# Deformable convolution: the offsets spread over the partitions by a DMA out of device memory instead of by selection matmuls

## The chip, the cores and the metric

One Trainium2 chip, all 8 NeuronCores. Each core computes one half of the output channels of one image (4 images, 2 halves of 64 channels); the cores do not talk to each other. The metric is the device time of the slowest core in microseconds.

## The reference

The input is x of shape (4, 128, 128, 128): image, channel, row, column. First the last 32x32 patch of each image goes through up to four rounds of a small attention across the images (with a test that stops it). Then comes the block in which the change lies:

```
xd      = relu(group_norm(conv1x1(x, w1)))            # 32 channels
offset  = conv3x3(xd, w_off)                          # 18 channels: (dy, dx) for each of 9 taps
for each tap k = (ky, kx) and pixel (y, x):
    sample xd at (y + ky + dy_k, x + kx + dx_k)       # bilinear: four neighbours, weights from the fractions
out1    = sum over taps of w_def[k] @ sample_k        # 32 channels
out     = relu(group_norm(conv1x1(out1 + xd, w3))) + x
```

## The kernel before

The kernel runs in stages. Stage one (`phase1`, until about 157 us) streams the whole image through TensorE for the 1x1 convolution, runs the patch attention beside it and ends with the first group norm. Stage two (`phase2`, about 157 to 495 us) is the deformable convolution and the output. A third stage is a fallback for offsets of more than one pixel and is not entered.

Stage two walks the 128 rows of the image in 8 chunks (`CHUNKS`) of 16 rows. The bilinear sampling is done as matrix products. The 128 columns of the image are cut into four strips (quadrants `q`) of 32 columns, the 32 source columns of a strip lie on 32 partitions, and four quadrants fill the 128 partitions. For each tap, each partition needs the weight max(0, 1 - |px - column|), where px is the x position that the tap samples for each of the strip's output pixels. So the offsets of a tap, which the 3x3 convolution leaves on two partitions of each quadrant (one for dx, one for dy), must be spread over all 32 partitions of the quadrant. How that is done is what changes.

The work is counted in slots: slot s is tap s mod 9 of chunk s div 9, 72 slots in all. For each slot, before the change:

- TensorE (`offsets(s)`, L1040 and L1042) multiplies a bf16 selection matrix `sel` of 128x128 with the tables `pxd` and `pyd`. One product (`ps_d`) is the distance px - column on every partition, the other (`ps_y`) the dy on every partition. So that the bf16 products are exact to fp32, x36 (the convolution's result) is cut into three bf16 parts (`cuts`, by GpSimd, or by VectorE for the first chunk), and small DMAs (`place_cuts`, L848) place them in `pxd` and `pyd`, four each for every chunk.
- ScalarE makes `away` = |ps_d| (L947), `ydown` = a copy of ps_y (L952) and `ady` = |ps_y| (L953).
- VectorE makes `hat` = min(away, 1) - 1 (L1114, the function `triangle`), GpSimd its negative `hatp` (L900), and VectorE the three weight planes (`weigh`, L1122, L1124, L1130).

Three slots make a set (one ky of one chunk). A set is sampled in two steps n (48 in all): TensorE multiplies the strips, transposed (`xT`), with the planes (`sample(n)`, L1078, 112 matmuls of 32x32), ScalarE copies the result out of PSUM (`keep`, L959), and TensorE multiplies it with the weights w_def (`add_taps`, L1052) into `ps_sum`. VectorE may run up to three sets ahead of TensorE (`PLANE_SETS`). Beside it, `fill` makes the 3x3 convolution of the chunk after next and the last 1x1 convolution of the chunk before (`ps_side`, L1018 to L1033).

Every engine's order is written out by hand, and semaphores tie the engines together. SyncE (SP) issues the DMAs in one fixed order: the normalised image `xd_padded` is stored to device memory (L854), and for each chunk come the position tables, the three shifted copies of the image for the convolution (`load_shifted`, L826), eight strip loads (`load_strips`, L837) and the core's part of x for the residual (`xres`, L866). After the last chunk there are a second group norm and 18 output stores.

## Time and profile before

| | us |
|---|---|
| median of 3 runs (500.79 to 501.56) | 501.2 |
| the profiled execution, its own time | 496.69 |
| span of its slowest core (core 4), first to last instruction | 495.0 |
| spans of the eight cores | 485.5 to 495.0 |
| busy in the span: TensorE matmul, VectorE, ScalarE, GpSimd | 392.2, 317.8, 210.6, 120.8 |
| packets of DMA, bytes | 60919, 61.51 MB |

The profile gives each engine's busy time in that one execution, its waits with what ended them, and every DMA packet. A TensorE that is busy for nearly all of a stretch bounds it; its granted clock is given as a share of 2.4 GHz (0.50 is 1.2 GHz). "DMA share" is the mean busy share of the core's 16 DMA engines, with the GB/s that they moved beside it. A DMA is worked off in packets, one for each contiguous row; a few packets of 4 bytes, one at the end of each share of it, count it as done on its semaphore.

### The profile page before, as it was taken

What the parts mean: (1) busy time and instruction counts of PE and PEld (TensorE: products, weight loads), DVE (VectorE), ACT (ScalarE), POOL (GpSimd) and SP (SyncE); (2) the same over time, 40 slices, a digit from 0 to 9 for tenths busy, and PEclk for the clock granted to TensorE, in tenths of its full rate; (3) what the DMA queues carried; (4) which work ended last, traced back from release to release, by engine and by line L of the source; (5) the groups of instructions that cost most, each with busy time, mean ns of one, the idle gap of its engine ahead of it and who ended that gap; (6) DMA issues with size and microseconds to landing.
All of it is one profiled execution on the core that took longest, in us unless ns stands there. A gap on an engine that the chain in (4) does not pass through costs nothing.

```text
span 495.0 us, 19096 instructions; the slowest of 8 cores (485.5 to 495.0 us)
## 1 busy us (share of the span) xinstructions
PE 392.2 (79%) x8520; PEld 270.0 (55%) x8520; DVE 317.8 (64%) x588; ACT 210.6 (43%) x426; POOL 120.8 (24%) x128
## 2 busy tenths in 40 slices
PE   0767969697626159899999999999999999999600
PEld 0223534344212015578778778778788788888500
DVE  0224737384574468879588788697697696971281
ACT  1300403131204054456556565556465565752181
POOL 5000000501200025244153263162262342420000
PEclk9995989998867658899999999999999999999955
DMA  8996999989600760552704406307108012000056
GB/s 208 304 311 220 272 348 261 331 267 320 214 1 1 177 130 5 110 114 53 131 3 90 93 6 118 63 12 131 44 19 161 7 29 61 5 5 3 1 143 200
DMA packets 60919, 61.51 MB, mean 124 GB/s; under 512 B 34032, under 2 KB 49456, under 8 KB 60320
## 3 DMA queue, kind: packets, MB, share of 16 engines
q1 hardware_dynamic: 59792, 56.97, 44.5%
q0 software_dynamic: 464, 2.79, 1.5%
q8 instruction: 68, 1.11, 1.0%
q10 hardware_dynamic: 576, 0.48, 0.4%
q14 instruction: 19, 0.16, 0.1%
HBM read 51.33 MB, written 6.46 MB: 117 GB/s over the span
## 4 chain that ended last, share of the span: by engine, by line
PE 49%; DVE 6%; SPq 4%; issue 3%; DMA 1%; POOL 1%; ACT 1%; DVEq 0%; POOLq 0%; ACTq 0%
PE ps_v L1078 21%; PE ps_sum L1052 13%; PE ps_side L1031 5%; PE ps_d L1040 4%; SPq L848 3%; PE ps_side L1018 3%; PE ps_y L1042 3%; DVE h_all L1214 2%; SPq L854 1%; DMA pyd<-cuts 1%; DVE planes L1124 1%; PE ps_side L1033 1%; DVE hat L1114 1%; DMA pxd<-cuts 0%; DVE xres L1160 0%
## 5 line engine op out<-in xcount | busy, mean ns | idle before, releaser
L1078 PE MATMUL ps_v<-planes,xT 32*32 32x252 f32 (+5 forms) x5376 | 124.1, 304 | 1.2 <-issue 1.2
L900 POOL TENSOR_SCALAR hatp<-hat 128x512 f32<-128x512 f32 x72 | 67.9, 943 | 200.3 <-DVE hat L1114 193.8
L1078 PEld LDWEIGHTS ps_v<-planes,xT 32*32 32x32 f32 x5376 | 97.3, 105 | 30.1 <-issue 11.3
L1052 PEld LDWEIGHTS ps_sum<-vs,wbd 128*128 128x128 f32 x576 | 78.0, 191 | 8.2 <-issue 0.8
L947 ACT ACTIVATE away<-ps_d 128x512 f32<-128x512 f32 x72 | 43.4, 602 | 88.3 <-PE ps_d L1040 88.3
L1114 DVE TENSOR_SCALAR hat<-away 128x512 f32<-128x512 f32 x72 | 41.2, 572 | 59.5 <-ACT away L947 59.5
L1052 PE MATMUL ps_sum<-vs,wbd 128*128 128x140 f32 (+2 forms) x576 | 78.4, 286 | 1.2 <-issue 0.5
L1130 DVE SCALAR_TENSOR_TENSOR planes<-ydown,hat 128x512 f32<-128x512 f32 x72 | 65.3, 908 | 0.8 <-ACT ady L953 0.6
L1124 DVE SCALAR_TENSOR_TENSOR planes<-ady,hat 128x512 f32<-128x512 f32 x72 | 55.2, 767 | 0.0
L1122 DVE SCALAR_TENSOR_TENSOR planes<-ydown,hatp 128x512 f32<-128x512 f32 x72 | 49.5, 687 | 0.5 <-POOL hatp L900 0.5
L959 ACT ACTIVATE vs<-ps_v 128x504 f32<-128x504 f32 (+1 forms) x96 | 42.8, 513 | 9.4 <-PE ps_v L1078 9.4
L952 ACT ACTIVATE ydown<-ps_y 128x512 f32<-128x512 f32 x72 | 43.0, 597 | 4.9 <-DVE planes L1122 4.5
L406 PE MATMUL ps_y<-xr,w_in 128*32 128x480 f32 x256 | 41.3, 677 | 4.3 <-issue 2.9
L953 ACT ACTIVATE ady<-ps_y 128x512 f32<-128x512 f32 x72 | 43.6, 606 | 0.0
L1040 PE MATMUL ps_d<-pxd,sel 128*128 128x512 bf16 x72 | 28.9, 402 | 15.9 <-DMA pxd<-cuts 13.2
L530 DVE BATCH_NORM_STATS2 y2stat<-ps_y 128x6 f32<-128x480 f32 x32 | 21.1, 658 | 21.2 <-PE ps_y L406 20.8
L1042 PE MATMUL ps_y<-pyd,sel 128*128 128x512 bf16 x72 | 28.5, 396 | 3.6 <-ACT ady L953 3.6
L425 PE MATMUL ps_k<-patch,proj 128*32 128x512 f32 x32 | 16.8, 650 | 15.8 <-DMA others<-in_patches 15.8
L1031 PE MATMUL ps_side<-sums,w3r 128*64 128x112 f32 x256 | 25.8, 265 | 1.6 <-DVE sums L1148 0.9
L318 POOL COPY shifted<-xres 32x2286 f32<-32x2286 f32 (+1 forms) x3 | 6.3, 2086 | 84.6 <-ACT xres L341 84.5
L1018 PE MATMUL ps_side<-shifted,w 96*32 96x448 f32 x192 | 23.6, 587 | 3.1 <-ACT shifted L967 3.1
L341 ACT ACTIVATE xres<-ps_y 128x256 f32<-128x256 f32 x16 | 6.2, 385 | 42.9 <-PE ps_y L415 42.9
(217 smaller groups left out, 457.8 us busy)
## 6 DMA issues: line engine op xcount, KB each, us to landing
xr<-in_x SPq DMA_DIRECT2D x16, 1920.0 KB, 14.5
shifted<-xd_padded SPq DMA_DIRECT2D x21, 320.0 KB, 5.6
xres<-in_xown SPq DMA_DIRECT2D x16, 256.0 KB, 4.2
out<-h_all SPq DMA_DIRECT2D x14, 256.0 KB, 4.1
xw<-xd_padded SPq DMA_DIRECT2D x28, 80.0 KB, 3.7
xd_padded<-xres SPq DMA_DIRECT2D x4, 520.0 KB, 7.2
others<-in_patches SPq DMA_DIRECT2D x1, 1536.0 KB, 14.0
h_all<-in_sel POOLq DMA_DIRECT2D x1, 1152.0 KB, 8.5
```

Source lines behind the costliest of these rows:

```text
L900: in_turn(nc.gpsimd.tensor_scalar(hatp[:, s % 2, :], hat[:, s % 2, :], -1.0, 1.0, ALU.mult, ALU.mult), hatp_ready, s + 1)
L947: nc.scalar.activation(away[:, s % 2, :], ps_d[:, :], ACT.Abs).then_inc(away_ready, 1)
L953: nc.scalar.activation(ady[:, s % 2, :], ps_y[:, :], ACT.Abs).then_inc(y_ready, 1)
L1031: nc.tensor.matmul(target[:, :, STRIDE * q:STRIDE * q + STRIDE], w3[:, q, :], sums[:, GROUP * b * STRIDE:GROUP * (b + 1) * STRIDE], start= ...
L1040: nc.tensor.matmul(ps_d[:, :], sel2[:, 0, k, :], pxd[:, t % 2, :], start=True, stop=True).then_inc(d_filled, 1)
L1042: nc.tensor.matmul(ps_y[:, :], sel2[:, 1, k, :], pyd[:, t % 2, :], start=True, stop=True).then_inc(y_filled, 1)
L1052: mm = nc.tensor.matmul(ps_sum[:, SUM_AT[g]:SUM_AT[g + 1]], wbd[:, TURN[g], K * ky + kx, :], vs[:, V_AT[g] + kx * WIDTHS[g]:V_AT[g] + (kx ...
L1078: mm = nc.tensor.matmul(out[IC * quad:IC * quad + IC], xT[part, t % 2, at + r * WINDOW:at + (r + 1) * WINDOW], moving, start=(r == i0 + ky ...
L1114: nc.vector.tensor_scalar(hat[:, s % 2, :], away[:, s % 2, :], 1.0, -1.0, ALU.min, ALU.add).then_inc(hat_ready, 1)
L1122: nc.vector.scalar_tensor_tensor(target, ydown[:, s % 2, :], 0.0, hatp[:, s % 2, :], ALU.max, ALU.mult).then_inc(planes_ready, 1)
L1124: nc.vector.scalar_tensor_tensor(target, ady[:, s % 2, :], -1.0, hat[:, s % 2, :], ALU.add, ALU.mult)
L1130: nc.vector.scalar_tensor_tensor(target, ydown[:, s % 2, :], 0.0, hat[:, s % 2, :], ALU.min, ALU.mult)
```

## The change

The table of offsets goes to device memory and comes back spread. GpSimd (VectorE for the first chunk) adds the constant columns to x36 (`moved`, one addition in place of four operations), and one DMA stores the 128x512 result as `positions` in device memory. For each slot one DMA (`load_positions`) then loads `pos`: in each quadrant the tap's two rows (dx and dy, which now lie side by side, 4096 bytes together) are read 32 times, once for each of the quadrant's partitions. There are four buffers (`POS`), and load s waits for the planes of slot s - 4. The selection matmuls, `sel`, `pxd`, `pyd`, `ydown` and the bf16 parts are gone. ScalarE makes `away` = |pos + steps| with a bias for each partition, `ady`, and now also `hat` = relu(1 - away); GpSimd makes the negative `hatn`; VectorE keeps the three planes. SP issues the loads slot by slot and the other loads between them.

```diff
+        def load_positions(eng, s):
+            if s >= POS:
+                eng.wait_ge(planes_ready, s - POS + 1)
+            t, k = divmod(s, TAPS)
+            rows = positions[t % 2, 2 * k:2 * k + 1, 0:1]
+            spread = bass.AP(tensor=rows.tensor, offset=rows.offset, ap=[[WINDOW * BANK, 4], [0, WINDOW], [1, 2 * BANK]])
+            eng.dma_start(pos[:, s % POS, :, :].rearrange("p n w -> p (n w)"), spread).then_inc(pos_loaded[s % POS], 16)
...
-                place_cuts(0)
-                sp.wait_ge(xd_stored, 16 * QUARTERS)
-                load_shifted(1)
-                load_strips(1)
-                for t in range(LAST):
-                    place_cuts(t + 1)
...
+                for s in range(ON_ACT, SLOTS):
+                    if s == FIRST_STORED:
+                        sp.wait_ge(xd_stored, 16 * QUARTERS)
+                        load_shifted(1)
+                        load_strips(1)
+                    for t in range(CHUNKS):
+                        if t >= 2 and s == TAPS * t - SHIFTED_BEFORE:
+                            load_shifted(t)
+                        if t >= 2 and s == TAPS * t - STRIPS_BEFORE:
+                            load_strips(t)
+                        if t and s == TAPS * t - STORE_BEFORE:
+                            sp.wait_ge(moved_ready, t + 1)
+                            sp.dma_start(positions[t % 2], moved[:, :]).then_inc(pos_stored, 16)
+                        if s == max(TAPS * t + OWN_AT, FIRST_STORED + 1):
+                            load_own(t)
+                    t = s // TAPS
+                    sp.wait_ge(pos_stored, 16 * (t + 1))
+                    load_positions(sp, s)
...
                 def distance(s):
-                    act.wait_ge(d_filled, s + 1)
+                    act.wait_ge(pos_loaded[s % POS], 16 * (s // POS + 1))
                     at_least(act, hat_ready, s - 1)
-                    nc.scalar.activation(away[:, s % 2, :], ps_d[:, :], ACT.Abs).then_inc(away_ready, 1)
+                    nc.scalar.activation(away[:, s % 2, :], pos[:, s % POS, 0, :], ACT.Abs, bias=steps[:, s % K:s % K + 1]).then_inc(away_ready, 1)
+                def triangle(s):
+                    act.wait_ge(away_ready, s + 1)
+                    at_least(act, hatn_ready, s - 1)
+                    at_least(act, planes_ready, s - 1)
+                    nc.scalar.activation(hat[:, s % 2, :], away[:, s % 2, :], ACT.Relu, bias=1.0, scale=-1.0).then_inc(hat_ready, 1)
...
-                def offsets(s):
-                    t, k = divmod(s, TAPS)
-                    pe.wait_ge(px_loaded, 16 * PLACED * (t + 1))
-                    at_least(pe, away_ready, s)
-                    nc.tensor.matmul(ps_d[:, :], sel2[:, 0, k, :], pxd[:, t % 2, :], start=True, stop=True).then_inc(d_filled, 1)
-                    at_least(pe, y_ready, s)
-                    nc.tensor.matmul(ps_y[:, :], sel2[:, 1, k, :], pyd[:, t % 2, :], start=True, stop=True).then_inc(y_filled, 1)
...
-                def triangle(s):
-                    dve.wait_ge(away_ready, s + 1)
-                    at_least(dve, hatp_ready, s - 1)
-                    at_least(dve, planes_ready, s - 1)
-                    nc.vector.tensor_scalar(hat[:, s % 2, :], away[:, s % 2, :], 1.0, -1.0, ALU.min, ALU.add).then_inc(hat_ready, 1)
```

On TensorE, in the second set of the first chunk, before: the end of one sampling step, two pairs of selection matmuls (L1040, L1042) around `add_taps` (L1052), and the next sampling step (L1078).

```order
L1040 MATMUL ps_d<-pxd,sel 128x512 [waits away_ready,px_loaded]
L1042 MATMUL ps_y<-pyd,sel 128x512 [waits y_ready2]
L1052 MATMUL ps_sum<-vs,wbd 128x168 [waits v_kept]
L1052 MATMUL ps_sum<-vs,wbd 128x168 x2
L1052 MATMUL ps_sum<-vs,wbd 128x140 x3
L1040 MATMUL ps_d<-pxd,sel 128x512 [waits away_ready,px_loaded]
L1042 MATMUL ps_y<-pyd,sel 128x512 [waits y_ready2]
L1078 MATMUL ps_v<-planes,xT 32x3x28 [waits v_kept,turned,planes_ready]
```

The same engine after the change, a step of a later set: `add_taps` (now L1043) stands directly ahead of the sampling (now L1069).

```order
L1043 MATMUL ps_sum<-vs,wbd 128x140 [waits v_kept]
L1043 MATMUL ps_sum<-vs,wbd 128x140 x2
L1043 MATMUL ps_sum<-vs,wbd 128x64 x3
L1069 MATMUL ps_v<-planes,xT 32x3x28 [waits v_kept,turned,planes_ready]
L1069 MATMUL ps_v<-planes,xT 32x3x28 x3
```

All 144 selection matmuls are gone from this engine, and nothing is added to it.

On SP, one chunk in the middle of stage two, before: the DMAs that place the parts, then the shifted copies and the strips (eight, of which two stand here).

```order
L848 DMA pxd<-cuts 27x1x512 [waits y_filled,cut_step]
L848 DMA pxd<-cuts 27x1x512 x3
L848 DMA pyd<-cuts 27x1x512 x4
L826 DMA shifted<-xd_padded 32x20x128 [waits side_filled]
L826 DMA shifted<-xd_padded 32x20x128 x2
L837 DMA xw<-xd_padded 32x20x32 [waits sums_ready2]
L837 DMA xw<-xd_padded 32x8x32
```

The same engine after: the strip loads' end, position loads (L814) with the core's part of x and the shifted copies between them, the store of the next table (L865), and again position loads.

```order
L841 DMA xw<-xd_padded 32x8x32
L814 DMA pos<-positions 128x1x1024 [waits planes_ready,pos_stored] x3
L846 DMA xres<-in_xown 64x1024 x2
L814 DMA pos<-positions 128x1x1024 [waits planes_ready,pos_stored]
L830 DMA shifted<-xd_padded 32x20x128 [waits side_filled]
L830 DMA shifted<-xd_padded 32x20x128 x2
L814 DMA pos<-positions 128x1x1024 [waits planes_ready,pos_stored] x3
L865 DMA positions<-moved 128x512 [waits moved_ready]
L814 DMA pos<-positions 128x1x1024 [waits planes_ready,pos_stored] x2
```

Eight small DMAs of each chunk gave way to one store and nine loads of 128 rows of 4096 bytes, all in the one SP queue (load 0 and the first store are ScalarE's).

## Rows read from the trace of the kernel before

**Rows 1.** Page, first section: busy us, share of the span, instructions.

```profile
PE 392.2 (79%) x8520; PEld 270.0 (55%) x8520; DVE 317.8 (64%) x588; ACT 210.6 (43%) x426; POOL 120.8 (24%) x128
```

**Rows 2.** Windows: stretch, length, engines' busy us, PEclk, DMA share, GB/s.

```profile
175.00:205.00 30.00, 22.99 (x425) 11.51 (x426) 25.20 (x37) 16.44 (x33) 12.36 (x13) 0.77 0.32 58
205.00:462.00 257.00, 254.65 (x6289) 203.48 (x6287) 192.90 (x295) 144.75 (x301) 90.27 (x88) 0.99 0.30 60
```

**Rows 3.** Chain that ended last, 314 to 318 us: start, us, what.

```profile
314.76 0.32 PE ps_d L1040
315.08 0.22 PE ps_y L1042
315.30 1.57 PE ps_sum L1052 x12
```

**Rows 4.** Groups by line: busy us, mean ns; idle before, releaser.

```profile
L1040 PE MATMUL ps_d<-pxd,sel 128*128 128x512 bf16 x72 | 28.9, 402 | 15.9 <-DMA pxd<-cuts 13.2
L1042 PE MATMUL ps_y<-pyd,sel 128*128 128x512 bf16 x72 | 28.5, 396 | 3.6 <-ACT ady L953 3.6
L1114 DVE TENSOR_SCALAR hat<-away 128x512 f32<-128x512 f32 x72 | 41.2, 572 | 59.5 <-ACT away L947 59.5
L1122 DVE SCALAR_TENSOR_TENSOR planes<-ydown,hatp 128x512 f32<-128x512 f32 x72 | 49.5, 687 | 0.5 <-POOL hatp L900 0.5
L1124 DVE SCALAR_TENSOR_TENSOR planes<-ady,hat 128x512 f32<-128x512 f32 x72 | 55.2, 767 | 0.0
L1130 DVE SCALAR_TENSOR_TENSOR planes<-ydown,hat 128x512 f32<-128x512 f32 x72 | 65.3, 908 | 0.8 <-ACT ady L953 0.6
L947 ACT ACTIVATE away<-ps_d 128x512 f32<-128x512 f32 x72 | 43.4, 602 | 88.3 <-PE ps_d L1040 88.3
L952 ACT ACTIVATE ydown<-ps_y 128x512 f32<-128x512 f32 x72 | 43.0, 597 | 4.9 <-DVE planes L1122 4.5
```

**Rows 5.** Packets of the DMAs, window 330 to 331.2 us, then its issue.

```profile
DMA packets 36, 0.03 MB, mean 23 GB/s; under 512 B 9, under 2 KB 36, under 8 KB 36
...
q1 hardware_dynamic: 36, 0.03, 11.8%
...
pxd<-cuts SPq DMA_DIRECT2D x1, 27.0 KB
```

**Rows 6.** Packets of the DMAs, window 312 to 315 us.

```profile
DMA packets 161, 0.54 MB, mean 180 GB/s; under 512 B 32, under 2 KB 32, under 8 KB 160
```

**Rows 7.** Windows as in rows 2, at high DMA share.

```profile
71.00:73.00 2.00, 2.00 (x17) 0.68 (x13) 1.44 (x9) 0.41 (x2) 0.00 (x0) 0.50 1.00 409
20.00:40.00 20.00, 15.31 (x330) 6.69 (x322) 6.02 (x9) 3.69 (x8) 0.00 (x0) 0.88 1.00 317
166.00:172.00 6.00, 0.00 (x0) 0.00 (x0) 0.44 (x1) 0.00 (x0) 0.00 (x0) 0.50 0.93 210
476.00:479.00 3.00, 0.00 (x0) 0.00 (x0) 2.94 (x5) 3.00 (x6) 0.00 (x0) 0.50 0.93 205
```

**Rows 8.** DMA issues: KB each, median us to landing.

```profile
xres<-in_xown SPq DMA_DIRECT2D x16, 256.0 KB, 4.2
xw<-xd_padded SPq DMA_DIRECT2D x28, 80.0 KB, 3.7
xd_padded<-xres SPq DMA_DIRECT2D x4, 520.0 KB, 7.2
```

**Rows 9.** Chain that ended last, near the end: start, us, what.

```profile
452.39 2.69 PE ps_v L1078 x112
...
462.01 0.62 DVE sums L1146
```

More of the change, by code:

```diff
@@ L729, in _, with phase2 @@
                         nc.vector.scalar_tensor_tensor(part_of, ps_y2[:, h, :], chosen[:, C:C + 1], part_of, ALU.add, ALU.add).then_inc(patch_ready, 1)
-def phase2(nc, patch, xdp, xst, gn, h_all, hstat, flag, xres, xres_ready, xown, out, out_stored, first, last):
+def phase2(nc, patch, xdp, positions, xst, gn, h_all, hstat, flag, xres, xres_ready, xown, out, out_stored, first, last):
     with ExitStack() as ctx:
@@ L756, in phase2 @@
         x36 = sb("x36", [C, BANK])
-        left = sb("left", [C, BANK])
-        cuts = sb("cuts", [C, SPLIT, BANK], BF16)
+        moved = sb("moved", [C, BANK])
         far = sb("far", [C, CHUNKS])
@@ L838, in load_strips, with load_own @@
                                          pattern(xdp[:, place:place + 1], (PW, rows), (1, WINDOW))).then_inc(xw_loaded[t % XW_SETS], 16)
-                def place_cuts(t):
-                    sp.wait_ge(cut_step, CUTS * (t + 1))
-                    if t >= 2:
-                        sp.wait_ge(y_filled, TAPS * (t - 1))
-                    for to, first in ((pxd, 0),) if t == 0 else ((pxd, 0), (pyd, TAPS)):
-                        for q in range(4):
-                            line = WINDOW * q
-                            sp.dma_start(to[line:line + SPLIT * TAPS, t % 2, :],
-                                         cuts[line + first:line + first + TAPS, :, :].rearrange("p n w -> p (n w)")).then_inc(px_loaded, 16)
+                def load_own(n):
+                    for h in range(2):
+                        sp.dma_start(xres[OWN * h:OWN * h + OWN, n * HCHUNK:(n + 1) * HCHUNK],
+                                     xown[:, HCHUNK * (2 * n + h):HCHUNK * (2 * n + h + 1)]).then_inc(xown_loaded, 16)
                 sp.wait_ge(xd_made, 1)
@@ L973, in _ @@
                     drain(use)
-                act.wait_ge(cut_step, CUTS)
-                for q in range(4):
-                    line = WINDOW * q
-                    act.dma_start(pyd[line:line + SPLIT * TAPS, 0, :],
-                                  cuts[line + TAPS:line + 2 * TAPS, :, :].rearrange("p n w -> p (n w)")).then_inc(px_loaded, 16)
+                act.wait_ge(moved_ready, 1)
+                act.dma_start(positions[0], moved[:, :]).then_inc(pos_stored, 16)
+                act.wait_ge(pos_stored, 16)
+                for s in range(ON_ACT):
+                    load_positions(act, s)
                 for s in range(AHEAD):
@@ L1084, in _ @@
                     fill(use)
-                for s in range(AHEAD):
-                    offsets(s)
                 for n in range(STEPS):
-                    for s in taps_at(n)[:1]:
-                        offsets(s)
                     if n >= 2:
@@ L1129, in weigh @@
                         at_least(dve, v_filled, 2 * (u - PLANE_SETS + 1))
-                        nc.vector.scalar_tensor_tensor(target, ydown[:, s % 2, :], 0.0, hat[:, s % 2, :], ALU.min, ALU.mult)
+                        nc.vector.scalar_tensor_tensor(target, pos[:, s % POS, 1, :], 0.0, hat[:, s % 2, :], ALU.max, ALU.mult)
+                    elif a == 1:
+                        dve.wait_ge(hatn_ready, s + 1)
+                        nc.vector.scalar_tensor_tensor(target, ady[:, s % 2, :], -1.0, hatn[:, s % 2, :], ALU.add, ALU.mult)
+                    else:
+                        nc.vector.scalar_tensor_tensor(target, pos[:, s % POS, 1, :], 0.0, hatn[:, s % 2, :], ALU.min, ALU.mult).then_inc(planes_ready, 1)
                 def turn(t):
```

128 lines of the change are left out of this document (43 added, 85 removed).

## The prediction

> **What bounds the kernel now.** I read the page's busy times first, and TensorE leads with 79% of the span [rows 1]. The stretches tell more: from 205 to 462 us, nearly the whole sampling, TensorE is busy 254.65 of 257 us, VectorE 192.90, ScalarE 144.75, GpSimd 90.27, and the DMA engines 30% [rows 2]. So TensorE bounds stage two, and only what shortens its queue, or what newly starves it, moves the end. The groups agree: VectorE's idle time stands ahead of `hat` (59.5 us) and ends with ScalarE's `away`, and ScalarE's stands ahead of `away` (88.3 us) and ends with TensorE's ps_d [rows 4]. The reader is to see two engines that wait for the third.
>
> **What the change takes away.** The chain shows a pair of selection matmuls as 0.32 + 0.22 = 0.54 us ahead of the next work [rows 3]. They are pipelined, so their busy time (28.9 + 28.5 us [rows 4]) is not what goes; 72 pairs x 0.54 us = 39 us at most, and I take 35. On VectorE `hat` goes (41.2 us). ScalarE exchanges `ydown` for `hat`, one pass of 512 for another at about 600 ns, so it stays near 145 us in the stretch. GpSimd loses three of four operations for each chunk. On those three the edit costs nothing, and the cover is wide: after the change TensorE would need about 257 - 35 = 222 us of the stretch, VectorE about 193 - 41 = 152.
>
> **What it adds.** 72 loads of 128 x 4096 bytes = 524,288 bytes, 37.7 MB, all in SP's queue apart from one, and 8 stores of 262,144 bytes. Their price hangs on how many of the 16 DMA engines work on one load, and the rows let me bound that.
>
> A small DMA from `cuts` has 27 rows on the destination's side and 9 (of three pieces) on the source's. Its window holds 36 packets, 27 with data and 9 under 512 B [rows 5]: 9 shares, each counted once. The window with the two `xres` loads of 64 rows holds 32 packets under 512 B for two DMAs, 16 shares each [rows 6]. So the number of shares divides the outermost counts on both sides: 9 divides 27 and 9, 16 divides 64 and 64. The new load has 128 on the destination's side, but on the source's side the outermost count is 4 (quadrants), then 32 repeats with step 0, then 1024 elements. The largest number that divides 4 and 128 is 4. If the source counts, four engines carry each load and twelve none, and each of the four moves 131,072 bytes. The two rows would also fit a rule that looks at the destination alone, which gives 16; that is a rival below. The source is what I take, because the 27-row DMA did not use more shares than its source has rows, and a source dealt out in whole outermost groups can't be dealt to more than four.
>
> The Trainium skill says the first outright ("DMA: Bandwidth & Descriptors", section on why a DMA increments its semaphore by 16 and not by 1): the largest k up to 16 that divides the slowest non-1 dimension of both access patterns; its rules for kernel authors warn of a small outermost dimension. By that rule it is four engines as well; rows 5 and 6 agree with it and don't prove it for unequal sides.
>
> How fast is an engine? With the share at 1.00 all 16 moved 409 GB/s for 2 us, 25.6 GB/s each, and 317 GB/s for 20 us, 19.8 each [rows 7]. A load then takes 131,072 bytes / 25.6 GB/s = 5.1 us, or 6.6 us at 19.8. Slower rows exist: stores from 32 partitions moved 210 GB/s at a share of 0.93, 14.1 GB/s an engine, and those from 64 partitions 205, 13.8 an engine [rows 7], which would make 9.3 to 9.5 us. The nearest row is the long one, a steady stream of loads out of device memory with rows of about 4 KB; I take 6.6 us.
>
> These loads follow each other on the same four engines. The ring of four buffers does not hide this: load s + 4 is issued when the planes of slot s are done, some 5 us after it landed, while two or three loads still wait on the engines. So they stay busy, and everything else in the queue adds to them. The other transfers take, on every engine, 0.32 x 30 + 0.30 x 257 = 86.7 us [rows 2]; off that come the 56 small DMAs of the stretch, 0.118 x 1.2 = 0.14 us each [rows 5], 8 us, and on it the 8 stores, 16,384 bytes an engine at 19.8 GB/s, 7 us. That is 85 us.
>
> **The sum**, in us of the span:
> - Until 172 the four engines store the normalised image (share 0.93 until there [rows 7]); loads before that gain nothing.
> - 72 loads x 6.62 = 477; the other transfers 85. The last load is through at 734.
> - Landing, two dependent passes of ScalarE (0.6 each) and three of VectorE (0.69, 0.77 and 0.91 at most [rows 4]): 5.
> - From the last set's first sampling step to the last sum 462.0 - 452.4 = 9.6 [rows 9], with TensorE's clock perhaps lower than there.
> - From there to the end as now: 495.0 - 462.0 = 33 (the output's stage is untouched).
>
> This gives 782. The profiled execution's own time lies 1.7 above its span, so 783.5, and the runs' median 4.5 above that execution: 788. One chunk then takes 9 x 6.6 + 85/8 = 70 us on the four engines, against (257 - 35)/257 of its present 34 us on TensorE. The 35 us from TensorE are worth nothing under this cover. To break even, a load could take no more than (287 - 85)/72 = 2.8 us (the sampling now lasts from 175 to 462 [rows 2, 9]), or 47 GB/s an engine; no row has that.
>
> SP's own work does not decide: a strip load lands in 3.7 us [rows 8], eight of them stand between two position loads once in nine slots, and the engines have two loads to work off meanwhile. The first table now makes a trip to device memory, some 5 us (a median 4.2 us for a DMA of the same 256 KB [rows 8]); it lies beside the image's store, which lands in 7.2 [rows 8]. If that cover were gone, it would cost 5 us once.
>
> **The rivals.**
> 1. Four engines, and they get in each other's way: chance 0.36. Engine 0 fills partitions 0 to 31 in order and engine 1 partitions 32 to 63, in step. The stores from 32 or 64 partitions ran at 14 GB/s an engine and the streams over 128 at 20 to 26 [rows 7], so a narrower set of partitions halves the rate. At 9.3 us a load the sum is 72 x 9.3 + 172 + 85 + 48 + 6 = 981. For it: both of those stores have all 16 engines on half the partitions or fewer. Against: here only four engines write, and any lag between them parts them. The Trainium skill ("SBUF — State Buffer", the DMA port swizzle) puts partition p and p + 32 on one port, so two engines in step would share it; the trace's 14 against 25.6 GB/s agrees with a shared port, and whether the engines stay in step no row shows.
> 2. All 16 engines carry each load: faster, chance 0.12. At 32,768 bytes an engine a load takes 1.65 us, the loads 119 us and all transfers 204 of the 287; with four buffers they are ahead of need. TensorE still bounds, and the time is 501 - 35 = 466, within 458 to 474. It decides as soon as a load takes less than 2.8 us. For it: the destination is a plain 128 rows. Against: the 9 shares of rows 5.
> 3. The freed TensorE time is eaten by another engine, no change: chance 0.02. VectorE's 152 us against 222 speak against it.
>
> **How the numbers follow.** The forecast, four engines at 5.1 to 8 us a load, has 0.50. Its ends are 680 (5.1 us a load) and 887 (8 us). The predicted time is 788. The range must take in rival 1 as well: up to 9.5 us a load, 1000 rounded. Below 680 it reaches to 640, should half of the 85 us of small transfers slip in beside the loads. 640 to 1000 leaves out rivals 2 and 3 and some 0.05 of the first two cases. Faster by more than 0.2% (about what a measurement of this kernel can tell): 0.12; within 0.2%: 0.01; slower: 0.87.
>
> **What the profile after would show.** The position loads' landing time far above 5 us, their window with 4 packets under 512 B for each load; a DMA share in the sampling that hangs near 0.25 to 0.35 (four engines of 16 all busy, the rest for the small transfers); `away` waiting for DMA; TensorE idle for half of the sampling, and its granted clock lower. If there are 16 small packets for each load and a landing under 5 us, rival 2 is true and my step from source to shares is wrong. If there are four and a load takes 9 us or more, rival 1 holds. Wrong in another way would be a rate of an engine that reads the same 4096 bytes 32 times which no row shows, on either side.

## The result and the profile after

The changed kernel takes 722.42 us (median of 4 runs, 719.29 to 723.88); the kernel before, beside it on the same chip, 501.38 us. The ratio is 1.437, with a 95% interval of 1.427 to 1.447. The forecast was 788 us in a range of 640 to 1000. Some executions of any of these kernels fall into a slower state, in which the cores of one die show a lower granted clock: medians here and in the table below are over all executions, intervals are over the undisturbed ones and stand only where there were enough, and beside e9, e10 and e11 only one execution of the kernel before was undisturbed, at 492.5 us.

The page of the profiled execution (core 7, the slowest; its eight cores span 703.7 to 720.3 us). First section, share of the chain by engine and by line, then three groups and three DMA issues:

```profile
span 720.3 us, 18645 instructions; the slowest of 8 cores (703.7 to 720.3 us)
PE 419.7 (58%) x8376; PEld 298.1 (41%) x8376; DVE 274.9 (38%) x513; ACT 223.8 (31%) x426; POOL 101.7 (14%) x103
...
DMA 32%; SPq 31%; PE 7%; issue 3%; DVE 2%; ACT 1%; POOL 0%; ACTq 0%; POOLq 0%; DVEq 0%
DMA positions<-moved 18%; SPq L830 14%; DMA pos<-positions 14%; SPq L841 8%; SPq L814 7%; PE ps_sum L1043 2%; SPq L846 2%; PE ps_side L1017 2%; DVE h_all L1185 2%; PE ps_v L1069 1%; PE ps_side L1030 1%; ACT vs L955 0%; ACT hat L945 0%; PE ps_side L1022 0%; ACT shifted L960 0%
...
L1043 PE MATMUL ps_sum<-vs,wbd 128*128 128x140 f32 (+2 forms) x576 | 114.2, 365 | 182.0 <-ACT vs L955 181.9
...
L1103 DVE SCALAR_TENSOR_TENSOR planes<-pos,hat 128x512 f32<-128x512 f32 x72 | 50.4, 700 | 284.2 <-ACT hat L945 284.2
L939 ACT ACTIVATE away<-pos,steps 128x512 f32<-128x512 f32 x72 | 51.9, 721 | 322.9 <-DMA pos<-positions 322.9
...
shifted<-xd_padded SPq DMA_DIRECT2D x21, 320.0 KB, 15.5
xres<-in_xown SPq DMA_DIRECT2D x16, 256.0 KB, 11.7
...
positions<-moved SPq DMA_DIRECT2D x7, 256.0 KB, 17.8
```

Read the idle times from the bottom up. ScalarE's `away` waits 322.9 us for the position loads, VectorE's first plane 284.2 us for ScalarE's `hat`, TensorE 181.9 us for ScalarE's copies. Before, the same ladder ended at TensorE [rows 4]; now it ends at a DMA. The other transfers suffer as well: `xres` lands in 11.7 us where it took 4.2 [rows 8].

The windows (columns as in rows 2): the 30 us of [rows 2], the sampling from 205 us on, and eleven quiet microseconds in it.

```profile
175.00:205.00 30.00, 0.00 (x0) 0.00 (x0) 4.22 (x6) 4.21 (x8) 1.72 (x2) 0.50 0.53 126
205.00:680.00 475.00, 286.26 (x6395) 233.43 (x6402) 170.42 (x253) 168.36 (x322) 86.05 (x78) 0.79 0.40 111
427.00:438.00 11.00, 3.07 (x12) 3.07 (x12) 4.64 (x8) 5.17 (x10) 2.12 (x2) 0.57 0.26 104
```

TensorE was busy 254.65 of 257 us [rows 2] and is now busy 286 of 475, at a granted clock of 0.79 in place of 0.99. In the quiet stretch hardly anything but position loads runs, and the DMA share is 0.26: about 4 of 16 engines. The packets of 427 to 434 us, and ScalarE's timeline over the quiet stretch (start, duration, then the idle time before it and what ended it):

```profile
DMA packets 184, 0.74 MB, mean 105 GB/s; under 512 B 4, under 2 KB 4, under 8 KB 184
...
q1 hardware_dynamic: 184, 0.74, 25.7%
```

```profile
427.23 0.72 ACT L939 ACTIVATE away<-pos,steps 128x512 f32<-128x512 f32 x1 [6.63 <-DMA pos<-positions]
...
432.23 0.72 ACT L939 ACTIVATE away<-pos,steps 128x512 f32<-128x512 f32 x1 [3.25 <-DMA pos<-positions]
...
437.23 0.72 ACT L939 ACTIVATE away<-pos,steps 128x512 f32<-128x512 f32 x1 [2.35 <-DMA pos<-positions]
```

In these 7 us one load completes (its `away` is the one at 432.23), and it has four small packets: four shares. The three `away` start exactly 5.00 us apart: 131,072 bytes an engine in 5.00 us, 26.2 GB/s. From the first `away` (197.33 us) to the last (670.39 us) the kernel walks at this pace with the other transfers on top, 61.4 to 62.6 us for each of the chunks in the middle, against 34.4 to 35.7 before.

One thing on SP was not expected. Its timeline before, and after:

```profile
202.97 1.56 SPq L826 DMA_DIRECT2D shifted<-xd_padded  x3
```

```profile
390.19 4.15 SPq L846 DMA_DIRECT2D xres<-in_xown  x2
394.44 0.57 SPq L814 DMA_DIRECT2D pos<-positions  x1
395.05 18.47 SPq L830 DMA_DIRECT2D shifted<-xd_padded  x3
413.62 2.98 SPq L814 DMA_DIRECT2D pos<-positions  x1
```

The same three DMAs keep SP for 1.56 us before and for 18.47 us now. It waits for no semaphore in that time: issuing itself is held up while loads are queued.

The stores of the next table suffer in the same way, and SP waits for each before it issues the next chunk's loads:

```profile
SPq L814 <- DMA positions<-moved: 49.5, 8, 6.3
```

That is 49.5 us in all, 8 times. The store issued at 420.40 us lands 17.48 us later. By the trace's packet records twelve of its sixteen shares are through at 426 us, and the other four, on the engines that carry the loads, come between 435.2 and 437.4 us. Such landings are the 18% of the chain that the page shows; what they cost beyond the loads ahead of them no run separates.

### The profile page after: what moved, and what is told of

It reads as the page before. It is cut to its first block, busy times and chain, and to the rows that moved or that the text cites. A ratio compares the mean times of both kernels' runs of the same rounds, so it can differ in the third digit from the quotient of the medians.

```text
span 720.3 us, 18645 instructions; the slowest of 8 cores (703.7 to 720.3 us)
## 1 busy us (share of the span) xinstructions
PE 419.7 (58%) x8376; PEld 298.1 (41%) x8376; DVE 274.9 (38%) x513; ACT 223.8 (31%) x426; POOL 101.7 (14%) x103
## 4 chain that ended last, share of the span: by engine, by line
DMA 32%; SPq 31%; PE 7%; issue 3%; DVE 2%; ACT 1%; POOL 0%; ACTq 0%; POOLq 0%; DVEq 0%
DMA positions<-moved 18%; SPq L830 14%; DMA pos<-positions 14%; SPq L841 8%; SPq L814 7%; PE ps_sum L1043 2%; SPq L846 2%; PE ps_side L1017 2%; DVE h_all L1185 2%; PE ps_v L1069 1%; PE ps_side L1030 1%; ACT vs L955 0%; ACT hat L945 0%; PE ps_side L1022 0%; ACT shifted L960 0%
## 5 line engine op out<-in xcount | busy, mean ns | idle before, releaser
L1043 PE MATMUL ps_sum<-vs,wbd 128*128 128x140 f32 (+2 forms) x576 | 114.2, 365 | 182.0 <-ACT vs L955 181.9
L1043 PEld LDWEIGHTS ps_sum<-vs,wbd 128*128 128x128 f32 x576 | 103.9, 250 | 190.3 <-ACT vs L955 188.7
L1103 DVE SCALAR_TENSOR_TENSOR planes<-pos,hat 128x512 f32<-128x512 f32 x72 | 50.4, 700 | 284.2 <-ACT hat L945 284.2
L939 ACT ACTIVATE away<-pos,steps 128x512 f32<-128x512 f32 x72 | 51.9, 721 | 322.9 <-DMA pos<-positions 322.9
L903 POOL TENSOR_SCALAR hatn<-hat 128x512 f32<-128x512 f32 x72 | 75.6, 1050 | 454.1 <-ACT hat L945 399.0
L1069 PE MATMUL ps_v<-planes,xT 32*32 32x252 f32 (+5 forms) x5376 | 133.6, 321 | 3.3 <-issue 3.3
L1069 PEld LDWEIGHTS ps_v<-planes,xT 32*32 32x32 f32 x5376 | 101.7, 111 | 31.1 <-issue 10.1
L1106 DVE SCALAR_TENSOR_TENSOR planes<-ady,hatn 128x512 f32<-128x512 f32 x72 | 49.8, 692 | 36.2 <-POOL hatn L903 36.2
L1108 DVE SCALAR_TENSOR_TENSOR planes<-pos,hatn 128x512 f32<-128x512 f32 x72 | 56.1, 779 | 0.0
L949 ACT ACTIVATE ady<-pos 128x512 f32<-128x512 f32 x72 | 44.1, 613 | 0.0
L945 ACT ACTIVATE hat<-away 128x512 f32<-128x512 f32 x72 | 44.1, 613 | 0.0
L1030 PEld LDWEIGHTS ps_side<-sums,w3r 128*64 128x64 f32 x256 | 25.6, 152 | 4.0 <-issue 2.5
L423 PE MATMUL ps_k<-patch,proj 128*32 128x512 f32 x32 | 18.7, 714 | 14.5 <-DMA others<-in_patches 14.5
L339 ACT ACTIVATE xres<-ps_y 128x256 f32<-128x256 f32 x16 | 6.2, 385 | 49.9 <-PE ps_y L413 49.9
## 6 DMA issues: line engine op xcount, KB each, us to landing
xr<-in_x SPq DMA_DIRECT2D x16, 1920.0 KB, 13.8
xres<-in_xown SPq DMA_DIRECT2D x16, 256.0 KB, 11.7
positions<-moved SPq DMA_DIRECT2D x7, 256.0 KB, 17.8
```

The source lines that it names most:

```text
L903: in_turn(nc.gpsimd.tensor_scalar(hatn[:, s % 2, :], hat[:, s % 2, :], -1.0, 1.0, ALU.mult, ALU.mult), hatn_ready, s + 1)
L939: nc.scalar.activation(away[:, s % 2, :], pos[:, s % POS, 0, :], ACT.Abs, bias=steps[:, s % K:s % K + 1]).then_inc(away_ready, 1)
L1030: nc.tensor.matmul(target[:, :, STRIDE * q:STRIDE * q + STRIDE], w3[:, q, :], sums[:, GROUP * b * STRIDE:GROUP * (b + 1) * STRIDE], start= ...
L1043: mm = nc.tensor.matmul(ps_sum[:, SUM_AT[g]:SUM_AT[g + 1]], wbd[:, TURN[g], K * ky + kx, :], vs[:, V_AT[g] + kx * WIDTHS[g]:V_AT[g] + (kx ...
L1069: mm = nc.tensor.matmul(out[IC * quad:IC * quad + IC], xT[part, t % 2, at + r * WINDOW:at + (r + 1) * WINDOW], moving, start=(r == i0 + ky ...
L1103: nc.vector.scalar_tensor_tensor(target, pos[:, s % POS, 1, :], 0.0, hat[:, s % 2, :], ALU.max, ALU.mult)
```

## The experiments

Times are medians; a ratio is to the kernel before in the same job.

| | what | us | before | ratio (95%) |
|---|---|---|---|---|
| after | 4 engines a load | 722.4 | 501.4 | 1.437 (1.427-1.447) |
| e3 | 8 engines | 614.7 | 498.6 | 1.231 (1.225-1.237) |
| e4 | 4 engines, half the bytes (one run) | 553.0 | 498.6 | |
| e2 | 16 engines, one DMA | 566.3 | 498.6 | 1.132 (1.124-1.141) |
| e1 | 16 engines, four DMAs | 525.4 | 498.6 | 1.046 (1.038-1.055) |
| e5 | e1, quadrants 0, 2, 1, 3 | 526.8 | 500.3 | 1.050 (1.041-1.060) |
| e6 | e1, shifted copies first | 523.3 | 500.3 | 1.047 (1.041-1.053) |
| e7 | dx by DMA, dy by matmul | 513.5 | 500.3 | |
| e8 | before + traffic, one by one | 641.2 | 500.3 | 1.284 (1.274-1.295) |
| e9 | before + traffic, four buffers | 524.0 | 503.1 | |
| e10 | e7, loads by set | 516.6 | 503.1 | |
| e11 | e1, loads by set | 580.8 | 503.1 | |
| e12 | only the weight on ScalarE | 494.3 | 494.5 | 1.001 (0.999-1.004) |

**e1: the same bytes over all 16 engines.** Four DMAs, each with 32 as its outermost count on both sides.

```diff
-            spread = bass.AP(tensor=rows.tensor, offset=rows.offset, ap=[[WINDOW * BANK, 4], [0, WINDOW], [1, 2 * BANK]])
-            eng.dma_start(pos[:, s % POS, :, :]..., spread)
+            for q in range(4):
+                spread = bass.AP(tensor=rows.tensor, offset=rows.offset + q * WINDOW * BANK, ap=[[0, WINDOW], [1, 2 * BANK]])
+                eng.dma_start(pos[WINDOW * q:WINDOW * q + WINDOW, s % POS, :, :]..., spread)
```

> Each position load is split into four, one for each quadrant, with 32 rows on both sides; the same bytes are read from the same table. My theory (the outermost count 4 of the source confines a load to four DMA engines): each part now goes out in 16 shares, a slot's loads take 1.3 to 2.4 us of the engines in place of 5.0, TensorE bounds again without its 144 selection matmuls: about 470 us (458 to 495; the upper end if SP, which issues 36 position DMAs for each chunk at some 0.6 us, is late). Rival (the source is slow because the same 4096 bytes are read 32 times): the reads are the same, so the time stays above 680 us.

525.4 us: of the 221 us that the change cost, 27 remain. The bytes, the buffers and the waits are the same; what changed is the number of engines that carry a load (and three more issues for it), so that is the cause of nearly all, with what follows from it on SP and for the table's store. The time is still 30 us above the range that was expected (458 to 495); that is taken up below.

**e2 and e3: one DMA, but with 16 and with 8 shares.** The table is stored four times (e3: twice) for each quadrant, so that the outermost count of the source is 16 (8).

```diff
-            spread = bass.AP(..., ap=[[WINDOW * BANK, 4], [0, WINDOW], [1, 2 * BANK]])
+            spread = bass.AP(..., ap=[[WINDOW * BANK, 4 * COPIES], [0, WINDOW // COPIES], [1, 2 * BANK]])
```

> The table in device memory holds each quadrant's rows four times, so a single load of 128 rows has the outermost count 16 on the source's side. My theory: 16 shares, about 466 us (458 to 485), the store of four copies (1 MB a chunk) being hidden. Rival (re-read source): each row is still read 8 times by neighbours, so well above 600 us. Rival (partitions 0 to 31 and 32 to 63 filled in step share a way into the memory): a load takes up to 2.4 us, still hidden, so the same 466 us, but packets longer than the 159 ns of the quiet stretches.

> As the run with sixteen blocks but with two copies: outermost count 8, eight engines a load. My theory: 2.5 us a load, 9 x 2.5 = 23 us a chunk and some 13 to 17 us of other transfers on the same engines, 36 to 40 us a chunk against 30 of TensorE: 500 to 545 us. Rival (something other than the number of engines makes the changed kernel slow, for instance SP's issue): no clear step between four, eight and sixteen.

566.3 and 614.7 us, both above what was expected (458 to 485 and 500 to 545). The destination is the same plain 128 rows as in the changed kernel; what differs is the source's outermost count, 4, 8, 16, and, against the changed kernel, a store of the table that is two or four times as large and goes out as four DMAs. The time falls 722, 615, 566. The profiled cores' traces have 3217, 3889 and 4465 small packets of 4 bytes, for 4, 8 and 16. Loads of 8 and 16 shares in place of 4 make 72 x 4 = 288 and 72 x 12 = 864 more, the stores 8 x 48 = 384 more in both, together exactly the 672 and 1248 by which the counts differ. So the source's count sets the number of engines, and the reading that looks at the destination alone falls.

**e4: 4 engines, half the bytes.** Only the row of dx is loaded, and used as dy too: this kernel leaves the real dy out.

```diff
-            ap=[[WINDOW * BANK, 4], [0, WINDOW], [1, 2 * BANK]]
+            ap=[[WINDOW * BANK, 4], [0, WINDOW], [1, BANK]]
```

> The changed kernel, but each load brings only the first of the two rows (2048 in place of 4096 bytes a partition, still 128 rows and source count 4); the dy of a tap is left out and dx stands in its place, so the output is not the convolution's. My theory (bytes on four engines): a load takes 2.5 us in place of 5.0, 72 x 2.5 = 180 us less: 542 us (530 to 575). Rival (a fixed time for each DMA or descriptor, or SP's issue): nearly no change, above 690 us.

553.0 us, within what was expected. Bytes for each engine set the time, not the number of DMAs. ScalarE's timeline shows 2.58 us between two loads with nothing between them:

```profile
426.31 0.72 ACT L939 ACTIVATE away<-pos,steps 128x512 f32<-128x512 f32 x1 [4.53 <-DMA pos<-positions]
428.89 0.72 ACT L939 ACTIVATE away<-pos,steps 128x512 f32<-128x512 f32 x1 [0.82 <-DMA pos<-positions]
431.47 0.72 ACT L939 ACTIVATE away<-pos,steps 128x512 f32<-128x512 f32 x1
```

**Why not 466?** With 16 engines my rival 2 promised 466 us. e1, e2, e3, e4 and e11 in one window each (205 to 480 us, columns as in rows 2, in this order):

```profile
205.00:480.00 275.00, 243.64 (x6019) 196.95 (x6012) 169.52 (x247) 163.06 (x314) 76.80 (x75) 0.91 0.81 181
```

```profile
205.00:480.00 275.00, 215.80 (x5195) 172.90 (x5175) 149.39 (x213) 140.10 (x270) 68.47 (x66) 0.90 0.86 190
```

```profile
205.00:480.00 275.00, 187.29 (x4355) 151.02 (x4347) 115.70 (x168) 112.70 (x217) 56.98 (x53) 0.82 0.67 145
```

```profile
205.00:480.00 275.00, 221.97 (x5473) 182.82 (x5463) 153.61 (x227) 149.95 (x288) 71.98 (x70) 0.89 0.50 114
```

```profile
205.00:480.00 275.00, 210.55 (x4982) 168.56 (x4967) 139.81 (x204) 132.06 (x254) 66.44 (x63) 0.90 0.81 161
```

The last two numbers are the DMA share and the GB/s. Take off what the other transfers had before, 60 GB/s at a share of 0.30 [rows 2]: the loads of e1 move 121 GB/s on 0.51 x 16 = 8.2 engines, 14.8 GB/s each (an estimate), those of e2, its larger stores counted with them, 130 on 9.0, 14.5. A lone load in the changed kernel had 26.2. The packets point the same way: one of 4096 bytes took 159 ns (median of the packet records from 205 to 480 us) in the changed kernel, 252 in e1, 256 in e2, 240 in e3. So the DMA engines were busy for 0.81 to 0.86 of the time where I had counted on 204 of 287 us, 0.71. The rate is near that of the stores from 32 and 64 partitions, 14.1 and 13.8 [rows 7]. The next experiments ask what this costs, and where.

**e5: do neighbouring quadrants meet?** e1 with another order, `for q in (0, 2, 1, 3)`.

> As e1 (each slot's load as four DMAs of 32 rows, one for each quadrant), but the quadrants are issued in the order 0, 2, 1, 3. Theory A (what keeps e1 at 525 us and not at the 466 us of the full-width case is that shares of neighbouring quadrants, which run at the same time, meet at the same place on their way into SBUF): another order changes which ones run together, so the 4096-byte packets get shorter, the DMA share in the sampling falls below 0.75, and the time falls by 5 to 20 us, to 505 to 520 us. Theory B (the packets are long because 32-row DMAs are slow each by itself, or the limit is elsewhere): the order does not matter, 520 to 530 us, DMA share 0.81 as in e1.

526.8 us, the DMA share 0.81 again: the order does nothing, as theory B had it. The Trainium skill ("SBUF — State Buffer", on the DMA port swizzle) says that a 32-partition transfer reaches 8 of the 16 ports and that two transfers are not fused. e1's 181 GB/s at a share of 0.81, 223 at a full share against 409 for the wide loads [rows 7], is in keeping with it; that ports are the cause no run here shows. Against it as the whole cause speaks e2: its loads are single DMAs of 128 rows, and it moved no more, 190 GB/s at 0.86, 221 at a full share. Reads of the same few rows by many engines at once are a rival that no run here tests.

**e6: is it the start?** TensorE's second convolution waits 25.4 us in e1 for the shifted copies, which stand behind other loads.

```diff
-                    if s == FIRST_STORED:
+                    if s == ON_ACT:
                         sp.wait_ge(xd_stored, 16 * QUARTERS)
                         load_shifted(1)
+                    if s == 6:
                         load_strips(1)
...
-                        if s == max(TAPS * t + OWN_AT, FIRST_STORED + 1):
+                        if s == TAPS * t + (OWN_AT if t else 7):
                             load_own(t)
```

> As e1, but the shifted copies for chunk 1 are issued ahead of position load 1, and the strips of chunk 1 and the first part of x only behind load 5 and load 6. Theory A (e1 loses about 20 us once, at the start, because TensorE's second convolution waits 25.4 us for shifted copies that stand behind other loads): the wait of TensorE for the shifted copies falls under 10 us, and the time falls by 8 to 20 us, to 505 to 517 us. Theory B (the start is bound by the first position loads anyway, and the loss is spread over the chunks): 520 to 528 us.

The wait fell only to 20.4 us and the time to 523.3, no difference beside e1's 525.4: theory B. The copies, issued at 175.9 us on the profiled core, now take 10.0 us to land, while the DMA share from 175 to 205 us is 0.95. That the first loads' bytes hold them up is my reading, and not shown.

**e7 and e10: half of the change.** From chunk 1 on dx comes by DMA, dy keeps its matmul, and chunk 0 stays as it was. The lines stand for the slots of chunk 1 and later, and leave out much of the edit: the added store of dx, its buffers and SP's new order. e7 loads slot by slot, e10 one set of three taps at a time, 12 DMAs a chunk for 36, of the same bytes.

```diff
                 def distance(s):
...
+                    act.wait_ge(pos_loaded[m % POS], 64 * (m // POS + 1))
+                    nc.scalar.activation(away[:, s % 2, :], pos[:, m % POS, :], ACT.Abs, bias=steps[:, s % K:s % K + 1])
...
-                    at_least(pe, away_ready, s)
-                    nc.tensor.matmul(ps_d[:, :], sel2[:, 0, k, :], pxd[:, t % 2, :], ...)
```

> The kernel before, with one half of the change: from chunk 1 on dx comes spread by DMA (four DMAs of 32 rows of 2048 bytes a slot, four buffers), with the bias on ScalarE; dy stays with its selection matmul, and chunk 0 stays as it was. TensorE loses 63 of 144 selection matmuls, 0.32 us each on its path, 20 us; the DMA engines get 16.5 MB more instead of 37.7 MB. Theory A (a load over all 16 engines hides, and TensorE, still the bound, gives the time back): 478 to 488 us, faster than before by 2 to 4%. Theory B (the added traffic slows TensorE or the other loads in proportion to its bytes, half of what it did in e1): the gain is eaten up, 492 to 505 us.

> e7 (dx spread by DMA from chunk 1 on, dy by its matmul), but the dx of the three taps of a set comes in one load: four DMAs of 32 rows of 6144 bytes for each set, into two buffers, so that SP issues 12 position DMAs a chunk instead of 36; the bytes are the same. Theory A (e7 was held by SP, whose issues follow one another in the chain for nearly the whole chunk): SP's share of the chain falls, a chunk takes 31 to 33 us, and the kernel 480 to 492 us, faster than before. Theory B (the bytes or the added steps hold it): as e7, 505 to 517 us.

513.5 and 516.6 us, both slower than before; e7 lies above both of its theories, e10 at theory B. e10 did what it was made for, SP's share of the chain fell from 14% to 2%, and nothing was gained: SP is not what holds these versions. The 20 us that TensorE was to give back did not arrive. What holds them stays open, and DMA traffic is at most a part of it: cut e10's 240 to 480 us into slices of 5 us, and TensorE is idle for 22.7 us, 10.4 of them in the 21 slices whose DMA share is below 0.50.

**e11: the whole change by sets.** Bytes as in e1, a third of the DMAs, with rows of 12288 bytes.

```diff
-            rows = positions[t % 2, 2 * k:2 * k + 1, 0:1]
+            rows = positions[t % 2, 2 * K * ky:2 * K * ky + 1, 0:1]
...
-                spread = ... ap=[[0, WINDOW], [1, 2 * BANK]]
+                spread = ... ap=[[0, WINDOW], [1, 2 * K * BANK]]
```

> The whole change as in e1 (dx and dy by DMA over all 16 engines), but by sets of three taps: four DMAs of 32 rows of 12288 bytes for each set, two buffers of three taps, 12 position DMAs a chunk instead of 36, the shifted copies for chunk 1 ahead of them, the last parts of x last. Bytes as in e1. Theory A (SP's issue, 36 position DMAs a chunk and blocked further while the rings are full, is what keeps e1 from using the time that TensorE gains): 480 to 505 us. Theory B (the DMA engines are the bound, 4.7 MB of positions a chunk at 180 GB/s are 26 us beside the other loads): 515 to 530 us as in e1. Theory C (two buffers of three taps give too little room, VectorE waits for whole sets): above 530 us.

580.8 us, 55 more than e1. The waits of e1 and of e11 (us in total, times, longest) show two parts:

```profile
ACT away L940 <- DMA pos<-positions: 67.6, 20, 15.9
...
PE ps_v L1070 <- issue: 21.9, 15, 3.9
```

```profile
ACT away L937 <- DMA pos<-positions: 96.1, 18, 20.0
...
PE ps_v L1067 <- issue: 52.1, 22, 5.3
```

`away` waits longer (28 us), as theory C has it, in which two buffers of a whole set give less room than four of a slot; its time, above 530 us, fits too. The second row is stranger: TensorE stands still in the middle of a sampling step, where no semaphore is waited for, 52 us in all. In the kernel before the same idle time is 1.2 us. The long rows are not its cause alone: e2, with rows of 4096 bytes, has 50.5 us of it. These are 28.6 us more than e1 has, and e2 is 41 us slower than e1:

```profile
PE ps_v L1076 <- issue: 50.5, 26, 5.1
```

**e8 and e9: traffic alone.** The kernel before with e1's four DMAs a slot, read into an unused part of the output buffer; nobody uses them. In e8 each waits for the one before it to land; e9 has four buffers, and each waits for the one four slots earlier.

```diff
+                def load_extra(s):
+                    sp.wait_ge(planes_ready, s)
+                    at_least(sp, extra_loaded, 64 * (s - 3))
...
+                    for q in range(4):
+                        spread = bass.AP(tensor=xdp.tensor, ..., ap=[[0, WINDOW], [1, 2 * BANK]])
+                        sp.dma_start(extra[WINDOW * q:WINDOW * q + WINDOW, :], spread).then_inc(extra_loaded, 16)
```

> The kernel before, unchanged in all that it computes, with nothing but traffic added: in 63 of its 72 slots four DMAs of 32 rows of 4096 bytes (e1's form and bytes), read from the stored image into the end of the output buffer, which is not in use yet; nobody waits for them but the next one. Theory A (traffic itself slows the sampling: TensorE's idle time under its own issue, which was 1.2 us before and 21.9 us in e1, comes with the DMA load): that idle time rises to 10 to 25 us and the time to 512 to 530 us. Theory B (the traffic harms nothing, and e1's loss lies in its waits for positions and at its start): 500 to 506 us, idle under issue below 4 us.

e8 took 641.2 us, which neither theory had. The wait list names the flaw, mine: SP, which waits for each landing, places the tables of the next chunk up to 23.9 us late, seven times.

```profile
PE ps_d L1054 <- DMA pyd<-cuts: 124.2, 7, 23.9
```

Its window between two such waits tells the rest:

```profile
332.00:357.00 25.00, 25.00 (x591) 19.64 (x589) 22.08 (x33) 15.15 (x32) 11.54 (x11) 1.00 0.50 135
```

TensorE is busy for all of 25 us with the DMA share at 0.50. In this stretch the traffic takes nothing from it.

> e8 again, with the flaw taken out: in e8 SP waited for the landing of each extra load before the next one, and so placed the position tables late. Here the extra loads (four DMAs of 32 rows of 4096 bytes a slot, nobody uses them) go into four buffers in the unused part of the output buffer, one for each of 42 slots from the first chunk to the fifth, and each waits only for its slot and for the load four slots earlier. Theory A (traffic slows TensorE inside the sampling, as its idle time under its own issue grew with the DMA share in e1, e2 and the version with dx alone): chunks with traffic take 36 us or more instead of 34.4 us, and the kernel 510 us or more. Theory B (e8's chunks kept the pace of before between the waits for tables, so traffic alone does not slow TensorE): 500 to 506 us, chunks 34.4 to 35 us.

e9 took 524.0 us: 23 us more than the kernel before in the first job (501.4) and 32 more than the 492.5 us beside e9, with nothing taken from or added to the engines but traffic, in 42 of the 72 slots. Three windows of it:

```profile
257.00:266.00 9.00, 9.00 (x172) 5.16 (x164) 3.75 (x6) 3.43 (x7) 3.35 (x3) 0.74 0.98 206
266.00:275.00 9.00, 6.26 (x113) 4.62 (x113) 3.61 (x7) 2.50 (x6) 3.68 (x4) 0.64 0.95 224
276.00:296.00 20.00, 19.92 (x509) 16.42 (x512) 14.85 (x25) 11.40 (x23) 4.66 (x5) 1.00 0.77 157
```

At a share of 0.77 TensorE is busy 19.92 of 20 us; at 0.95 and 224 GB/s it is idle for 2.7 of 9, beside a clock of 0.64. But at 0.98, just before, it is busy for all of 9 us: a full share does not always cost. e10 in a stretch at 0.93 has 8.93 of 11:

```profile
311.00:322.00 11.00, 8.93 (x248) 7.32 (x252) 7.80 (x14) 5.25 (x11) 2.80 (x3) 0.97 0.93 210
```

e9's chain ahead of these windows shows a second way in which traffic costs, a late load of something else, for which TensorE waits 2.3 us and then runs at the clock of 0.74 of the first window:

```profile
248.30 6.73 DMA shifted<-xd_padded
255.03 0.14 issue
255.16 1.72 PE ps_side L1042 x8
```

So theory A of e9 holds in its time (over 510 us), though not for every chunk: chunk 1 takes 35.1 us with its traffic. From 205 to 400 us TensorE is idle for 14.3 us in e9, for 2.3 before. The link with the DMA share is loose. In slices of 5 us from 215 to 480 us e1's idle time falls mostly where the share is 0.95 or more (16.4 of 22.3 us, in 19 of 53 slices), but e9 loses only 3.8 us in its eleven slices of that kind from 205 to 400 us.

What TensorE waits for in these standstills can be read from the packet records: its instructions. They come over the same DMA engines, in packets of 16,384 bytes (67 of them in e1, the page's instruction queue 8). Take every stretch from 200 to 520 us in which TensorE stood still for over 0.4 us inside a sampling step: e1, e2, e9 and e11 have 61 of them on their profiled cores. Every one ends 0.87 to 1.83 us (median 1.5) after the last such packet is through, while the median distance of two such packets is 5.3 to 6.7 us. In e9 the packet from 264.83 us takes 3.09 us, where the others take 0.9 to 1.5, and TensorE stands from 266.74 to 269.48. So the standstills are instructions that arrive late. That they are late because the engines are busy fits e9, which added only traffic; at which engine and behind what they wait no run shows.

**e12: the weight on ScalarE alone.** The kernel before, with `hat` made by ScalarE and no DMA added.

```diff
-                    nc.vector.tensor_scalar(hat[:, s % 2, :], away[:, s % 2, :], 1.0, -1.0, ALU.min, ALU.add)
+                    nc.scalar.activation(hat[:, s % 2, :], away[:, s % 2, :], ACT.Relu, bias=1.0, scale=-1.0)
```

> The kernel before with one other part of the change alone: ScalarE makes the weight, relu(1 - away), after the three passes that it had; GpSimd makes its negative; VectorE keeps the three planes, in the changed kernel's order. The positions stay with the selection matmuls and no DMA is added. Theory A (this part of the change is harmless, since ScalarE has 44 us of room to give in a span that TensorE bounds, and all of the loss lies in the position loads): within 1% of before, 496 to 506 us. Theory B (the weight on ScalarE makes its copies out of PSUM late, so that TensorE waits for them): 508 us or more.

The ratio is 1.001 (0.999 to 1.004): nothing. VectorE falls and ScalarE rises beside a TensorE that is as busy as in [rows 2]:

```profile
205.00:462.00 257.00, 254.08 (x6291) 203.87 (x6270) 158.43 (x232) 175.03 (x361) 91.82 (x88) 0.99 0.28 58
```

With e1 this leaves the position loads, and what they do to other transfers, as the cause of the loss. No version tried beats the kernel before.

## Where the prediction held and where it missed

The measured 722 us lies in the forecast's own range of 680 to 887, and its cause, four engines a load, is the one that was given. That it lies no further from 788 is in part luck, as the terms below show.

- **Four engines a load** held: 4 small packets for the load of 427 to 434 us, a share of 0.26 in the quiet stretch, and e1 to e3 turn the number and the time with it. The Trainium skill's rule ("DMA: Bandwidth & Descriptors", on why a DMA increments its semaphore by 16 and not by 1) gives 4 for this source, and 8 and 16 for e3 and e2; the small packets agree for all three.
- **A load's time** was mis-sized: 6.62 us at 19.8 GB/s an engine was taken, 5.00 us at 26.2 was measured, just outside the lower bound of 5.1. The long row from which I took 19.8 had all 16 engines at work, and four alone are faster. 72 loads: 360 us for 477, 117 too many.
- **The other transfers** were mis-sized the other way. From the first load's issue (180.3 us) to the last `away` (670.4) are 490 us, and 490 - 360 = 130 in place of 85. Part of it is slower service: the share of 0.41 over these 490 us is 200 us an engine on average, 72 loads take 72 x 5.00 x 4/16 = 90 of it, and 110 remain for the others, where the kernel before had 0.30 x 287 = 86. The rest, some 20 us, is time in which the four engines had no work, or more of the others' work than the average; the runs do not part the two.
- **The start**: the first load was put at 172 us and goes out at 180.3, 8 us more. The table's trip is not the reason. Stage one, which the change leaves as it was, ends 7.4 us later on this profiled core than on the one before: the first store of the image is issued at 169.75 us in place of 162.40. From there to the first load are 10.5 us, where the forecast had 172 - 162.4 = 9.6. The cover by the image's store held to about 1 us, and the 8 us are chance, for the forecast.
- **The end** after the last load's landing: 5 + 9.6 + 33 = 47.6 was said, 720.3 - 670.4 = 49.9 measured.
- The sum: 782 - 117 + 45 + 8 + 2 = 720, the measured span. The two big errors have opposite signs, so the total is nearer than its terms, which is luck.
- **"SP's own work does not decide"** failed as it stands. SP makes up 31% of the chain, and three issues take 18.47 us, where the forecast had SP ahead of the engines. The full queues are what goes with it: in e1, with more issues but 16 engines a load, SP has 6% of the chain. In the changed kernel late issues may account for part of the 20 us above, which was not separated. That the store of the table lands 17.8 us after its issue (median) and SP waits 49.5 us for it was not in the forecast either.
- **TensorE's 35 us are worth nothing** held: it stood idle for 182 us until ScalarE's copies.
- **The break-even at 2.8 us a load** failed. e3's loads have 65,536 bytes an engine, 2.5 us at the measured 26.2 GB/s, and it is 23% slower than before; e1's would be 1.25 us by the same rate. A load's own time is not the price once eight or more engines are in play: their packets take 1.5 to 1.6 times as long (240 to 256 ns for 159), and what stands beside them, TensorE's instructions too, is late.
- **Rival 1**, engines in each other's way, did not happen with four engines (26.2 GB/s each), but a rate near its 14 GB/s is what e1 and e2 ran at. **Rival 2** was refuted as to its premise for this kernel, and as to its price, 466 us, by e1 and e2. **Rival 3** has nothing for it.
- What the profile was to show: four small packets, `away` waiting for DMA, a lower clock (0.79), all seen; the DMA share was 0.40 for 0.25 to 0.35, and TensorE busy 60% for the "half".

## What to carry to other kernels

Read the outermost count of both sides of a DMA before anything else: a source that repeats rows with step 0 may have an outermost count of 4, and then a quarter of the DMA engines works. To price a transfer that replaces cheap matmuls, count what it does to the share of busy DMA engines, not only its own landing: 9 matmul pairs of 0.54 us a chunk are 5 us, the 4.7 MB that replace them cost more in every form tried. Where TensorE stands still without a semaphore and the DMA share is high, look at the packets of the instruction queue: added traffic can make the instructions late.

## What the runs showed of the hardware

- Four engines with rows of 4096 bytes read again and again from one place: 26.2 GB/s each. With 16 engines on the same loads beside the other transfers: about 14.5 to 14.8 GB/s each (an estimate from the shares); a packet of 4096 bytes takes 159 ns in the one case and 252 to 256 in the other (medians).
- SP's issue of three DMAs took 1.56 us with free engines and 18.47 us with loads queued ahead, with no semaphore in it.
- A store of 16 shares behind such loads had twelve shares through within 6 us and the last four 17 us after its issue.
- TensorE's instructions come in packets of 16,384 bytes over the DMA engines. In e1, e2, e9 and e11 all 61 standstills inside a sampling step ended 0.87 to 1.83 us after such a packet. By the wait lists TensorE's idle time without a semaphore inside the sampling steps is 21.9 us in e1, 50.5 in e2, 52.1 in e11, and 1.2 before.
- In windows of 9 to 25 us of e8 and e9 TensorE lost at most 0.1 us at DMA shares of 0.50, 0.77 and 0.98, and 2.7 us at 0.95.
- ScalarE's pass over 512 elements from SBUF took 721 ns with a bias for each partition and 613 ns for `ady` without one (the page after, L939 and L949), from PSUM without one 602 ns [rows 4].
